# Loading x transposed and scaling its columns, splitting the output sums between ScalarE and GpSimd, with new instruction orders

**Profile.** The page is one execution under the profiler, slowest core; times in us unless marked ns, Lnnn a source line. Parts: engine busy times, 40 slices in busy tenths (PEclk is TensorE's granted clock), DMA queues, the critical chain, the costliest instruction groups (busy, mean ns, idle before and its releaser), DMA issues.

```text
span 415.0 us, 12941 instructions
## 1 busy us (share of the span) xinstructions
PE 397.9 (96%) x4330; PEld 344.5 (83%) x4330; DVE 376.1 (91%) x889; ACT 333.2 (80%) x691; POOL 273.9 (66%) x429
## 2 busy tenths in 40 slices
PE   8898899999999999999999999999999999998993
PEld 4566799888988898888988999888988999886772
DVE  6968989999999999999999999999999999987677
ACT  2468888888888888888888888888888888888841
POOL 5684788888886666776666666776666666733311
PEclk9999999999999999999999999999999999999999
DMA  8676678887676656666766466666666556554001
GB/s 273 191 163 158 164 165 213 213 213 191 164 185 160 145 129 159 166 167 150 173 147 144 102 162 165 168 168 164 159 145 144 143 134 152 143 142 99 28 28 51
DMA packets 131938, 63.59 MB, mean 153 GB/s; under 512 B 39808, under 2 KB 131296, under 8 KB 131872
## 3 DMA queue, kind: packets, MB, share of 16 engines
q1 hardware_dynamic: 130576, 61.08, 59.5%
q10 hardware_dynamic: 1296, 1.68, 1.2%
HBM read 35.04 MB, written 24.81 MB: 144 GB/s over the span
## 4 chain that ended last, share of the span: by engine, by line
PE 87%; DVE 6%; issue 2%; ACT 2%; POOL 2%; DMA 1%; DVEq 0%; POOLq 0%; ACTq 0%
PE M L1143 20%; PE M L1155 13%; PE psO L1102 12%; PE M L1134 10%; PE psS L1083 9%; PE psA L1114 8%; PE M L1191 6%; PE M L1185 2%; PE psA L1127 2%; PE psA L1128 2%; PE psA L1121 2%; DVE nm L871 1%; DMA X<-in_x 1%; DVE st L879 1%; ACT ph L582 1%
## 5 line engine op out<-in xcount | busy, mean ns | idle before, releaser
L862 DVE TENSOR_TENSOR pl<-psS,ph 128x512 f16<-128x512 f32 x192 | 120.9, 643 | 19.2 <-ACT psS L584 17.7
L582 ACT ACTIVATE ph<-psS,sscale 128x512 f16<-128x512 f32 x192 | 123.8, 645 | 2.4 <-PE psS L1083 2.3
L584 ACT ACTIVATE psS<-psS,sscale 128x512 f32<-128x512 f32 x192 | 118.5, 617 | 0.0
L871 DVE TENSOR_REDUCE nm<-psA 128x8 f32<-128x616 f32 x126 | 97.8, 776 | 4.6 <-PE psA L1114 3.7
L499 POOL TENSOR_TENSOR kbd<-kth,headmask 128x616 f16<-128x616 f16 x64 | 76.6, 1218 | 2.7 <-ACT kth L569 2.5
L1102 PE MATMUL psO<-vh,ph 128*128 128x34 f16 (+1 forms) x704 | 73.2, 178 | 1.7 <-DVE pl L862 1.6
L1102 PE MATMUL psO<-vh,pl 128*128 128x34 f16 (+1 forms) x704 | 72.7, 177 | 0.0
L1102 PE MATMUL psO<-vl,ph 128*128 128x34 f16 (+1 forms) x704 | 72.6, 177 | 0.0
L481 POOL TENSOR_TENSOR vm<-vf,vmask 128x336 f32<-128x336 f32 x32 | 24.3, 759 | 70.9 <-ACT vf L606 70.5
L1102 PEld LDWEIGHTS psO<-vh,ph 128*128 128x128 f16 x704 | 61.0, 96 | 5.8 <-DVE pl L862 2.6
L1083 PE MATMUL psS<-qst,kst 128*128 128x256 f16 x352 | 63.9, 271 | 0.0
(11 more groups left out here) (139 smaller groups left out, 806.5 us busy)
## 6 DMA issues: line engine op xcount, KB each, us to landing
qst<-qt_scratch SPq DMA_DIRECT2D x32, 288.0 KB, 3.5
X<-in_x SPq DMA_DIRECT2D x32, 256.0 KB, 4.5
qt_scratch<-qh SPq DMA_DIRECT2D x64, 128.0 KB, 2.4
out<-ost SPq DMA_DIRECT2D x32, 256.0 KB, 3.1
qst<-qt_scratch SPq DMA_DIRECT2D x32, 240.0 KB, 4.4
qt_scratch<-ql SPq DMA_DIRECT2D x32, 128.0 KB, 2.6
zc<-in_zz SPq DMA_DIRECT2D x32, 90.0 KB, 4.2
qst<-mh SPq DMA_DIRECT2D x32, 88.0 KB, 2.7
```

The lines of the kernel that those rows point to most:

```text
L582: nc.scalar.activation(ph[:, e, 0:n, :], src, ACT.Exp, scale=sscale[:, 0:1])
L584: nc.scalar.activation(src, src, ACT.Exp, scale=sscale[:, 0:1]).then_inc(ph_ready, 1)
L862: nc.vector.tensor_tensor(pl[:, e, 0:n, :], psS[e][:, 0:n * S].rearrange("p (n q) -> p n q", n=n), ph[:, e, 0:n, :], ALU.subtract).then_in ...
L871: nc.vector.tensor_reduce(nm[:, t, 8 * h:8 * h + 8].rearrange("p (g h) -> p g h", g=2), src, AX.X, ALU.max, negate=True).then_inc(max_read ...
```

**Timings so far.**

- median of 3 runs: 418.06 us (417.0 to 418.45)
- profiled execution: 416.78 us, span 415.0 us
- TensorE matmul busy: 397.9 us, 96%
- VectorE / ScalarE / GpSimd busy: 376.1 / 333.2 / 273.9 us
- TensorE on the chain that ended last: 87%
- DMA moved: 63.59 MB, mean 153 GB/s

**Computes.**

```python
def xattn(x, z, Wq, Wkv, Wo):            # x (32, 256, 256), z (32, 77, 128), 16 heads of 16
    Q = (x @ Wq.T).reshape(B, xN, 16, 16)
    KV = (z @ Wkv.T).reshape(B, zN, 2, 16, 16)
    attn = softmax(einsum('bqhd,bkhd->bhqk', Q, K) * 0.25)
    return einsum('bhqk,bkhd->bqhd', attn, V).reshape(B, xN, 256) @ Wo.T

def ffn(x, Ws1, Ws2, W1, W2, Wr):
    shared = square(relu(x @ Ws1)) @ Ws2
    prob = trunc(softmax of the top 2 of x @ Wr)     # nearly always 0
    return shared + sum over the 8 experts of prob * expert(x)

x = x + xattn(layernorm(x), ctx_512, Wq, Wkv, Wo)
x = x + ffn(layernorm(x), Ws1, Ws2, W1, W2, Wr)
```

**Modification.** From the fourth batch on, the host's transposed copy of x is loaded as xT. GpSimd computes 1/std of the rows as before, the values are stored to memory (rs_scratch) and read back broadcast over all partitions (rsb), and GpSimd multiplies xT by them straight into xnT; the transposes by TensorE and the copy by ScalarE are gone for these 29 batches. The output sum is split: ScalarE scales the second product out of bank M0 into ost, and GpSimd adds y. y is now kept in X itself, so the buffer yb and GpSimd's copy back to X go. The first step is written out before the loop, an eighth batch w (four ahead) takes the statistics, and the orders of all engines change; many empty semaphore increments (stand_alone) go. Only the core of the diff is shown.

```diff
+            def load_xt(b):
+                sp.dma_start(xT[:, b.k % 3, :, :], xt_d[:, b.k, :, :]).then_inc(xt_in[b.k % 3], DMA)
+
+            def store_scales(b):
+                sp.wait_ge(rs_ready, b.at(1, 1) - FIRST_XT)
...
+                sp.dma_start(rs_d[b.par].rearrange("(p t) -> p t", p=P), rs1[:, b.par, :]).then_inc(rs_stored[b.par], DMA)
+
+            def load_scales(b):
+                sp.wait_ge(rs_stored[b.par], scales_of(b))
+                sp.wait_ge(xnT_ready, b.at(1, 1) - 2)
+                sp.dma_start(rsb[:, b.par, :], rs_d[b.par:b.par + 1, :].to_broadcast([P, S])).then_inc(rs_in[b.par], DMA)
...
+            def scale_transposed(b):
+                pool.wait_ge(xt_in[b.k % 3], (b.k // 3) * DMA)
+                pool.wait_ge(rs_in[b.par], scales_of(b))
+                pool.wait_ge(q_done, (b - 1).at(1, 1))
+                halves = lambda t: t.rearrange("p k (t q) -> p k t q", t=2)
+                nc.gpsimd.tensor_tensor(halves(xnT[:, :, :]), halves(xT[:, b.k % 3, :, :]),
+                                        rsb[:, b.par, :].rearrange("p (q t) -> p t q", t=2).unsqueeze(1).to_broadcast([P, 2, 2, P]),
+                                        ALU.mult).then_inc(xnT_ready, 1)
...
-            def keep_y(f):
-                pool.wait_ge(y_ready, f.at(1, 1))
-                stand_alone(pool)
-                nc.gpsimd.tensor_copy(X[:, bass.ds(f.index() * 2, 2), :], yb[:, f.k % 4, :, :]).then_inc(y_kept, 1)
+            def outputs_added(g):
+                pool.wait_ge(outs_scaled, g.at(2, 2))
+                nc.gpsimd.tensor_tensor(ost[:, g.par, :, :], ost[:, g.par, :, :], X[:, g.index() * 2:g.index() * 2 + 2, :],
+                                        ALU.add).then_inc(out_ready, 2)
```

GpSimd's step:

```diff
-            def step(l, a, m, c, d, f, g):
+            def step(w, l, a, m, c, d, f, g):
+                if l.exists:
+                    diagonal_keys(l)
+                if w.exists:
+                    row_scales(w)
                 if f.exists:
                     scale_y(f)
                 if l.exists:
-                    diagonal_keys(l)
-                    scale_x(l)
-                if f.exists:
-                    keep_y(f)
+                    scale_transposed(l)
                 if m.exists:
                     split_v(m)
-                if isinstance(c.i, int) and c.k < LATE:
+                if g.exists:
+                    outputs_added(g)
+                if c.k < LATE:
                     split_keys(c.k + 1)
```

On ScalarE, called in its step between the copy of the maxima and the fourth exponentials:

```diff
+            def outputs_scaled(g):
+                act.wait_ge(ffn_done, g.at(1, 1))
+                if (g - 2).exists:
+                    act.wait_ge(out_stored[g.par], (g - 2).at2(DMA))
+                act.wait_ge(scale2, g.at(3, 3))
+                for j in range(2):
+                    nc.scalar.activation(ost[:, g.par, j, :], M0[:, j * D:(j + 1) * D], ACT.Copy,
+                                         scale=rsq[:, g.index() * 2 + j:g.index() * 2 + j + 1]).then_inc(outs_scaled, 1)
```

In TensorE's step:

```diff
-                    x_transposed(a)
-                if c.exists and not opening(c):
-                    scores(c, 0)
-                if g.exists:
-                    second_product(g)
+                    queries(a)
...
+                if g.exists:
+                    if d.exists:
+                        pe.wait_ge(onT_ready, d.at(1, 1))
+                    else:
+                        pe.wait_ge(hT_ready, g.at(1, 1))
+                    second_product(g)
...
+                if d.exists:
+                    if g.exists:
+                        pe.wait_ge(outs_scaled, g.at(2, 2))
+                    else:
+                        pe.wait_ge(onT_ready, d.at(1, 1))
+                    attention(d, M0)
```

More of the change, by code:

```diff
@@ L46 @@
 LATE = NKC - 1
+FIRST_XT = 3
 EARLY = 13
@@ L98, in call, with build @@
     def call(s):
[L99 removed]
+        step(*(s + n for n in (4, 3, 2, 1, 0, -1, -2, -3)))
     for s in range(first, last):
         call(Batch(0, s))
[L104 removed]
+def build(nc, x_d, xt_d, z_d, zz_d, wq_d, wk_d, wv_d, wo_d, w1r_d, ws2_d, w1_d, w2_d, ident_d, mask_d, headmask_d, sel_d, out_d):
     kt_d = nc.dram_tensor("kt_scratch", (2 * P, PARTS, NB * NK), FP16, kind="Internal").ap()
     qt_d = nc.dram_tensor("qt_scratch", (2, (H + 2) * HD, PARTS, S), FP16, kind="Internal").ap()
+    rs_d = nc.dram_tensor("rs_scratch", (2, S), FP32, kind="Internal").ap()
     ctx = ExitStack()
@@ L224, in build @@
         x_in = sem2("x_in")
+        xt_in = [sem(f"xt_in{n}") for n in range(3)]
+        rs_ready, rs_stored, rs_in = sem("rs_ready"), sem2("rs_stored"), sem2("rs_in")
         zc_in = sem2("zc_in")
@@ L268, in build, with scales_of @@
         g_hT, g_y = sem("g_hT"), sem("g_y")
+        def scales_of(b):
+            return ((b.k - FIRST_XT) // 2 + 1) * DMA
         def stand_alone(eng):
@@ L341, in _ @@
                 load_x(b + 2)
+            for b in (b0 + 3, b0 + 4):
+                load_xt(b)
+            sp.wait_ge(x_in[0], 2 * DMA)
+            load_x(b0 + 4)
             sp.wait_ge(qh_ready, 1)
@@ L362, in _ @@
             store_q(b1, ql, 1)
-            def step(l, a, m, c, d, f, g):
-                if isinstance(c.i, int) and 2 <= c.k <= LATE:
+            load_kst(b1)
+            sp.wait_ge(qt_stored[1], PARTS * DMA)
+            stack_q(b1)
+            sp.wait_ge(x_in[1], 2 * DMA)
+            load_x(b0 + 5)
+            store_scales(b0 + 3)
+            load_scales(b0 + 3)
+            sp.wait_ge(v_done, 1)
+            sp.dma_start(zc[:, 0, :], zz_d[:, 2, :]).then_inc(zc_in[0], DMA)
+            sp.wait_ge(xnT_ready, 4)
@@ L366, in step @@
+            load_xt(b0 + 5)
+            sp.wait_ge(qh_ready, 3)
+            store_q(b0 + 2, qh, 0)
+            store_q(b0 + 2, qh, 2)
+            sp.wait_ge(ql_ready, 3)
+            store_q(b0 + 2, ql, 1)
+            store_maxima(b1)
+            def step(w, l, a, m, c, d, f, g):
+                if 2 <= c.k <= LATE + 1:
                     sp.wait_ge(kt_stored, c.k * PARTS * DMA)
-                if c.k == NKC:
-                    sp.wait_ge(kt_stored, NKC * PARTS * DMA)
+                if l.exists:
+                    store_scales(l)
@@ L378, in step @@
+                if m.exists:
                     sp.wait_ge(qt_stored[m.par], m.at2(PARTS * DMA))
-                    stand_alone(sp)
                     stack_q(m)
[L381 to L390, removed]
@@ L405, in step @@
                     store_maxima(m)
-            schedule(sp, step, 0, NB)
+                if 1 <= c.k <= LATE:
+                    for n in range(PARTS):
+                        store_keys(c.k, n)
+                nx = w + 1
+                if nx.exists:
+                    sp.wait_ge(x_in[nx.par], (nx - 2).at2(DMA))
+                    load_x(nx)
+                if a.exists:
+                    sp.wait_ge(v_done, (a - 2).at(1, 1))
+                    sp.dma_start(zc[:, a.par, :], zz_d[:, a.k, :]).then_inc(zc_in[a.par], DMA)
+                if g.exists:
+                    store_output(g)
+                if nx.exists:
+                    sp.wait_ge(xnT_ready, (nx - 3).at(1, 1))
+                    load_xt(nx)
+            schedule(sp, step, 1, NB)
             for k in range(NB - 3, NB):
@@ L530, in _, with step @@
             split_v(Batch(0, 0))
+            row_scales(Batch(0, 3))
             diagonal_keys(Batch(0, 2))
-            def step(l, a, m, c, d, f, g):
+            diagonal_keys(Batch(0, 3))
+            scale_transposed(Batch(0, 3))
+            row_scales(Batch(0, 4))
+            split_v(Batch(0, 1))
+            split_keys(1)
+            def step(w, l, a, m, c, d, f, g):
+                if l.exists:
+                    diagonal_keys(l)
+                if w.exists:
+                    row_scales(w)
                 if f.exists:
@@ L658, in _, with step @@
             exps(b0, 0)
-            def step(l, a, m, c, d, f, g):
-                if a.exists:
-                    x_copied(a)
-                if c.exists and not opening(c):
+            x_copied(b0 + 2)
+            exps(b0, 1)
+            q_high(b0 + 2)
+            maxima_copied(b1)
+            later_keys(EARLY)
+            exps(b0, 2)
+            exps(b0, 3)
+            later_keys(EARLY + 1)
+            exps(b0, 4)
+            exps(b0, 5)
+            later_keys(EARLY + 2)
+            v_copy(b1)
+            def step(w, l, a, m, c, d, f, g):
+                if c.exists:
                     exps(c, 0)
-                if c.exists:
                     exps(c, 1)
@@ L936, in residual @@
                 dve.wait_ge(attn_done, d.at(1, 1))
[L937 to L940, removed]
+                nc.vector.tensor_tensor(X[:, bass.ds(d.index() * 2, 2), :], bank[:, 0:2 * D].rearrange("p (j c) -> p j c", j=2),
                                         X[:, bass.ds(d.index() * 2, 2), :], ALU.add).then_inc(y_ready, 1)
@@ L961, in _, with step @@
             maximum(b1, 0)
+            x_statistics(b2 + 1)
             maximum(b1, 1)
```

(132 more changed lines are left out.)

99 lines of the change are left out of this document (41 added, 58 removed).

**After the run.** New time over old: 1.313, so slower.

The changed kernel takes 547.45 us (median of 4 runs, 545.86 to 553.4) against 417.53 us for the kernel before in the same session: a ratio of 1.313, 95% interval 1.304 to 1.322. It is 130 us slower, where 406 us was forecast. Times and ratios leave out runs that are more than 1.5% above the fastest of their kernel: two of four (487.08 and 491.72 us) with the output stored later and the scales earlier, one of five (1326.98 us) with the loads of x transposed and the trips of the scales left out, and one (1001.28 us) of the kernel before.

A forecast was written before the change was run, and what follows sets the result against it. TensorE's full stream was taken to bound the kernel, so only work removed from it counts: 418.06 us less 29 x 0.43 = 12.5 us gives 405.6 us, forecast as 406 us, range 401 to 413.

The forecast's parts named there:

- TensorE would stay dense: On TensorE's stream: the new order keeps it as dense as before, with little lost density, so removed transposes shorten the kernel.
- The work of the other engines fits: Per batch, in a period of about 11.2 us: VectorE about 10.1 us, ScalarE about 10.3, GpSimd has room.
- The traffic: On DMA: 256 KB of x and 128 KB of broadcast scales more a batch, share from 0.65 to about 0.77.
- The rival: ScalarE in a shared bank or the late output store idles TensorE 0.6 us a batch: 423 us; chance of slower 0.10.
- ScalarE's share of the bank: ScalarE, about 0.92 busy between second product and output projection in one bank, as alternative source of the 0.6 us idle.
- the forecast 12.5 us: On TensorE: four transposes of xn, 0.43 us a batch, go in 29 of 32 batches with nothing in their place.

**Why the prediction was wrong.**

**The main cause.** 130 us were lost, most of it as TensorE's 105.3 us of waiting for the row maxima to arrive, and two parts of the change made them late, in about equal shares. The first: SyncE issues its transfers in order, and the output store in its list waits for GpSimd's new addition, which stands in GpSimd's order behind work that waits for transfers SyncE has yet to issue. With the output store alone moved one step later the kernel took 489.13 us instead of 547.45; with GpSimd's addition alone moved ahead of that work, 494.57 us. The second: the scales of a batch are stored as 128 pieces of 8 bytes. With the output stored one step later, and the scales stored one step earlier (which by itself gained nothing), the kernel took 483.0 us; with these small stores left out besides, 428.92 us. Taken in this order the 130 us are about 58 of the circle, 6 that are within the spread of the runs, 54 of the small stores and 11 that stayed; leaving out the small stores with the circle still closed was not tried.

**TensorE would stay dense: this step failed.** The forecast took the removed transposes as a gain "on the path that sets the end", on condition that the new order kept TensorE's stream full. TensorE had been in flight for 100 of 100 us; it fell to 77 of 100. The chain that ended last was 87% TensorE before and 4% after.

**The work of the other engines fits: right, with its sizes off.** VectorE's busy time fell from 376.1 to 360.8 us, or 0.53 us a batch where 0.95 was forecast; ScalarE's scaled evictions took 450 ns where 401 was assumed; GpSimd's multiply took 1286 ns where 1040 was assumed and its addition 1266. From 100 to 300 us no engine was busy over 0.78. But a sum of busy times says nothing of the order in which engines hand work to each other, and that was the limit.

**The traffic: sized by bytes, and that term failed.** The forecast added 256 KB of x transposed and 128 KB of broadcast scales a batch and came to a DMA share of 0.77. For the bytes alone that holds: with the output stored late and the small stores left out the share was 0.79 and 0.75 in the stretches from 100 to 200 and from 200 to 300 us. The store of the scales was not in the sum at all. It moves 1 KB a batch and cost (483.0 - 428.9) / 27 = 2.0 us a batch, more than the load of x transposed, 256 KB, cost in the same kernel: (483.0 - 460.2) / 26 = 0.9 us. What stands near it in the queue pays: with the stores the row maxima landed in 5.3 us (median), without them in 3.4. The records of the single packets in the two traces say more. The 8-byte packets themselves took 9 ns each (median), 2 us of the 16 DMA engines' time in all. What grew is packets of other transfers: of those of up to 2 KB, 897 took over 0.4 us with the stores, 55 us of the engines' time, and 152 without, 5 us. Many of them belong to what SyncE issues right behind the store: with the scales stored early, the pieces of 616 bytes (stores of keys) and 720 bytes (zc) took 76 and 89 ns (mean) instead of 35 and 40. In the changed kernel, where the loads of kst stand behind the store, the pieces of 616 and 720 bytes took 36 and 44 ns, and the 154-byte pieces of kst 19 instead of 16. The Trainium skill, "DMA: Bandwidth & Descriptors", section "Specifications", says that a transfer below 512 bytes makes the DMA engine read, modify and write. The price here agrees with that in so far as it does not go by the bytes, but it falls on the packets behind the store and not on its own, and no run shows that mechanism. The same 1 KB stored as one row was not tried, so the size of the pieces is the likely reason and not a shown one; shown is that the store is the cause, not why it slows its neighbours.

**The rival named the right place and the wrong size.** The forecast's slower case spoke of a late output store that blocks the DMA-issuing engine, and gave it 0.6 us a batch and 423 us. Its other half, ScalarE's share of the bank, did not come: among TensorE's waits in the changed kernel there is none for the scaled evictions. The output store alone cost 58 us, or 2 us for each of 29 batches, since the wait closes a circle: SyncE's lateness makes GpSimd late, and GpSimd's lateness makes SyncE late. A chance of 0.10 for slower was far too low for a change that adds two waits on transfers to a queue feeding all other engines.

**An idle TensorE also got slower.** Its granted clock was 0.90 from 100 to 200 us, so part of that stretch ran at the lower of its two levels (1.2 and 2.4 GHz), and its busy time rose by 32 us though it did less. The queries' matmuls took 498 ns (mean, 100 to 500 us) where they had taken 379 (mean, 100 to 380 us). In one step of the kernel with the output stored later and the scales earlier, TensorE waited 2.49 us, and the eight matmuls for the queries that followed a microsecond later took 3.24 us; a step without a wait took 1.89 us for them:

```profile
308.18 0.71 PE L1168 MATMUL psS<-qst,kst 128*128 128x256 f16 x4 [2.49 <-DMA qst<-mh]
308.69 0.72 PE L1199 MATMUL psA<-kbd,qh 128*128 128x308 f16 x2
309.20 3.24 PE L1240 MATMUL M<-xnT,wq 128*128 128x256 f32 x8
...
322.00 1.89 PE L1240 MATMUL M<-xnT,wq 128*128 128x256 f32 x8
```

**Where the forecast 12.5 us went.** The transposes of xn were to give back 0.43 us in each of 29 batches. With the output stored later and the small stores left out, 428.92 us is still 11 us above the kernel before. Two things are seen. The opening lost 8 us of TensorE's work (busy 44.4 of the first 60 us instead of 52.4, in the trace of this kernel), most of it in one wait of 8.4 us for the second batch's maxima; in the changed kernel that wait is 9.93 us, and SyncE issues these maxima at 42.49 us, behind the landing of the first scales and a load that waits for GpSimd. And a step in the steady part took 11.44 us (starts of the scores at 249.75 and 261.19) against 11.65, a gain of 0.21 us and not 0.43. Part of the other half shows in groups that now stand between products of the values: the second product holds 0.97 us to the start of its successor, where it held 0.87. In the trace without the small stores, then in that of the kernel before:

```profile
253.73 1.13 PE L1276 MATMUL M<-ws,hT 128*128 128x256 f32 x4
254.70 0.18 PE L1187 MATMUL psO<-vh,ph 128*128 128x34 f16 x1
```

```profile
201.62 1.03 PE L1191 MATMUL M<-ws,hT 128*128 128x256 f32 x4
202.49 0.29 PE L1114 MATMUL psA<-kbd,qh 128*128 128x308 f16 x1
```

No run isolates the opening or this spacing; 29 x 0.21 = 6 us is an estimate of what the removed transposes give when nothing waits.

**What to carry to other kernels.**

When a change lets an engine that issues transfers wait for a result, follow what that result itself waits for, through every in-order list: if the path comes back to a transfer further down the same list, the step time can become the length of that circle, however idle each engine is. Issue a store a step late, when its data has long been ready, or put the operation it waits for ahead of anything that waits for a transfer. Do not price a transfer by its bytes alone: ask also what stands behind it in the queue, and take the price of a store in very small pieces from a run that leaves it out.

**What the runs showed of the hardware that was not expected.**

A store of 1 KB in 128 pieces of 8 bytes cost 2.0 us a batch, twice a load of 256 KB, in a queue whose share was 0.7 to 0.8. Leaving 27 of them out took 52 us off the time of the 16 DMA engines, though their own packets account for 2 us: packets of other transfers grew, among them those issued right behind the store, at both places in the list where it stood.

In the kernel with the output stored later and the scales earlier, sending the row maxima from ScalarE's queue instead of SyncE's shortened their landing from 5.3 to 3.9 us (before the change: 2.7) and the kernel from 483.0 to 467.6 us. The Trainium skill, "DMA: Bandwidth & Descriptors", section "Issuing engines are not separate DMA queues", says that transfers of all issuing engines run on the same 16 DMA engines and interleave. The 3.9 us, still above the 2.7, agree with that: the other queue got around part of what was ahead of the maxima, not around the engines' load.
